# A gather-bound recommender kernel: loops written out, gathered rows scaled in place, bags summed on VectorE

## The chip, the cores and the metric

The kernel runs on one core of one Trainium2 chip. The metric is the device time of one execution in microseconds (us); the time of a version is the median of its runs.

## The reference, cut to what matters

For each of 1024 samples 32 fields of 64 numbers are made, and two attention layers and one logit are worked out over them. The change touches how the fields are made:

```python
onehot_fields = xx[onehot_i] * onehot_x[..., None]            # 20 fields
mh_fields = (xx[mh_i] * mh_x[..., None]).sum(axis=2)          # 2 fields, bags of 50 rows each
ctns_fields = ctns[..., None] * xy                            # 10 fields
y = jnp.concatenate([onehot_fields, mh_fields, ctns_fields], axis=1)
y = _attn_block(y, QW1, ...)    # Q, K, V, residual; softmax over the 32 fields; 4 heads of 32
y = _attn_block(y, QW2, ...)
out = sigmoid(y.reshape(B, -1) @ logitW.T + logitb)
```

So 120 rows of 256 bytes are looked up in xx (12500 x 64) for every sample.

## The kernel before

A unit is 16 samples, a block is two units. POOL (GpSimd) gathers the rows of a block with 30 indirect DMAs, each of one row for each of the 128 partitions: 5 slots of single fields and 25 of bags. The block's slots are two chunks of 15; each chunk has a semaphore of its own (`gathered`). Rows lie in two buffers (`rows`), and the gathers of a block wait until the chunk of the block before last that lies in their buffer has been scaled (`chunk_done`). The indices of a block are copied into `idx_now` first (`idx_ready`).

VectorE (DVE) scales a chunk (L572, `scaled <- rows, x_all`) once it has landed; behind a block's second chunk it folds 12 bag slots onto 12 others (L578) and copies indices (L583). TensorE (PE) puts the fields of a unit into `ps_y`: the continuous fields as a matmul of `xy_wide` with `ctns_diag` (L301), the single fields as 5 matmuls with slices of the identity (L308), the bags as 13 accumulating matmuls with `bag_sum` (L286). ScalarE (ACT) copies `ps_y` to `y1` (L530).

Then each layer runs: projections (L315, L322), K spread on ACT (L456), Q biased on DVE for the first layer (L623) and on ACT for the second (L447), scores (L341), maximum, shift, exponential, sum, reciprocal, product `normed` (L590 to L604), transposes (L617, or L610 and ACT's L485), attention (L356), residual (L330), relu (L491). `weigh` and `logit` (L628, L635) take the result in.

The order on each engine is written by hand in its `step(i)`: layer 1 of unit i, layer 2 of unit i-1, the end of layer 2 of unit i-2, and the making of the fields of unit i+1; DVE's step scales chunk i+2. Steps -1 to 2 and 55 to 65 are written out, the 52 between them are a loop of 13 trips of four units (`run_units`, on PE, ACT and DVE), in which waits and slices are reckoned through registers (`Unit`, `wait`, `bass.ds`). POOL has a loop of its own over pairs of blocks. Before the steps DVE makes the constants, `ctns_diag` (L691: 10 x 10240, the continuous inputs spread over a diagonal) among them.

Of the kernel before, what the change touches and what calls it, by code (L numbers as in the profile page):

```python
# [29 lines left out]
CONT = 10  # L31
BAG = 50
# [14 lines left out]

FOLD = MH_SLOTS // 2
BAG_SLOTS = (*range(OH_SLOTS, OH_SLOTS + FOLD), *range(OH_SLOTS + 2 * FOLD, SLOTS))
COLS = UNIT * FIELDS  # L50
GROUP = 4
GROUPS = UNIT // GROUP
GROUP_COLS = GROUP * FIELDS
OUT_COLS = SAMPLES // P

EARLY = (0, SAMPLES - BLOCK, 0)
LATE = (SAMPLES - BLOCK, BLOCK, OUT_COLS)
DMA = 16
LOOP_FIRST = 3
LOOP_UNITS = 4  # L60
LOOP_TRIPS = 13


class Unit:


    def __init__(self, base, offset, quarter=None):
        self.base, self.offset, self.quarter_base = base, offset, quarter

    def __add__(self, k):  # L70
        return Unit(self.base, self.offset + k, self.quarter_base)

    def number(self):
        return self.offset if self.base is None else self.base + self.offset

    def quarter(self):

        n = self.offset // 4
        return n if self.base is None else self.quarter_base + n

    def mod(self, k):
        return self.offset % k

    def inside(self, first, last):

        return self.base is not None or first <= self.offset <= last

    def is_number(self, n):

        return self.base is None and self.offset == n  # L90


def wait(engine, semaphore, unit, k):

    if unit.base is not None:
        engine.wait_ge(semaphore, unit.base + (unit.offset + k))
    elif unit.offset + k > 0:
        engine.wait_ge(semaphore, unit.offset + k)


def run_units(engine, first, last, one):

    loop_end = LOOP_FIRST + LOOP_UNITS * LOOP_TRIPS
    for n in range(first, LOOP_FIRST):
        one(Unit(None, n))
    with engine.Fori(0, LOOP_TRIPS) as trip:
        base = engine.snap(trip * LOOP_UNITS)
        for r in range(LOOP_UNITS):
            one(Unit(base, LOOP_FIRST + r, trip))
    for n in range(loop_end, last + 1):  # L110
        one(Unit(None, n))


def build(nc, a, out):
    with ExitStack() as ctx:  # L115
# [14 lines left out]
        ctns_t = sb("ctns_t", [CONT, SAMPLES])  # L130
        xy_wide = sb("xy_wide", [CONT, P])
# [9 lines left out]

        ctns_diag = sb("ctns_diag", [CONT, SAMPLES * CONT])

        bag_sum = sb("bag_sum", [P, MULTI * BLOCK])


        idx_now = [sb(f"idx_now{b}", [P, SLOTS], I32) for b in range(2)]
        rows = [sb(f"rows{b}", [P, SLOTS, EMB]) for b in range(2)]
        scaled = [sb(f"scaled{b}", [P, SLOTS, EMB]) for b in range(2)]
# [34 lines left out]
        layer_loaded = sem("layer_loaded")  # L184
        idx_step = sem("idx_step")
        idx_ready = sem("idx_ready")
        gathered = [[sem(f"gathered{b}{c}") for c in range(2)] for b in range(2)]
        consts_ready = sem("consts_ready")
        chunk_done = sem("chunk_done")
        bag_folded = sem("bag_folded")  # L190
        y_out = sem("y_out")
        y1_ready = sem("y1_ready")
# [25 lines left out]

        pe_gate = sem("pe_gate")
        pool_gate = sem("pool_gate")  # L220
# [16 lines left out]
        def _(sp):  # L237
# [4 lines left out]
            sp.dma_start(logit_w[:, :], a["logit_w"]).then_inc(layer_loaded, DMA)  # L242
            for n, part in enumerate((EARLY, LATE)):

                sp.wait_ge(answer_ready, n + 1)
                first, count, _ = part
                sp.dma_start(out[first:first + count].rearrange("(p n) -> p n", n=OUT_COLS),
                             of_part(answer, part)).then_inc(stored, DMA)
            sp.wait_ge(stored, 2 * DMA)

        @block.gpsimd
        def _(pool):
            def gather_block(parity, n, free):

                for c in range(2):
                    if c == 0:

                        pool.wait_ge(idx_ready, n + 1)
                    if free is not None:
# [9 lines left out]
            gather_block(0, 0, None)  # L269
            gather_block(1, 1, None)  # L270
            with pool.Fori(1, BLOCKS // 2) as pair:  # L271
                two = pool.snap(pair * 2)
                four = pool.snap(pair * 4)
                gather_block(0, two, four - 3)
                gather_block(1, two + 1, four - 1)

        @block.tensor
        def _(pe):
            def bags_in(u):

                half = UNIT * u.mod(2)
                parity = u.mod(4) // 2
                to = ps_y[0:EMB, :].rearrange("p (s f) -> p f s", f=FIELDS)[:, ONEHOT:ONEHOT + MULTI]
                sums = bag_sum[:, :].rearrange("p (f s) -> p f s", f=MULTI)[:, :, half:half + UNIT]
# [3 lines left out]
                last.then_inc(y_out, 1)  # L288

            def fields_in(u):  # L290

                half = UNIT * u.mod(2)
                parity = u.mod(4) // 2

                pe.wait_ge(bag_folded, (u.quarter() * 2 + parity) + 1)

                wait(pe, y1_ready, u, 0)
                y = ps_y[:, :].rearrange("p (s f) -> p s f", f=FIELDS)

                first = u.number() * (UNIT * CONT)  # L300
                nc.tensor.matmul(y[:, :, ONEHOT + MULTI:],  # L301
                                 xy_wide[:, :],
                                 ctns_diag[:, bass.ds(first, UNIT * CONT)].rearrange("p (s c) -> p s c", c=CONT),
                                 start=True, stop=True)
                picks = ident[:, :].rearrange("p (q s) -> p q s", s=BLOCK)[:, :, half:half + UNIT]
                for t in range(OH_SLOTS):
                    fields = y[0:EMB, :, t:ONEHOT:OH_SLOTS].rearrange("p s q -> p q s")
                    nc.tensor.matmul(fields, scaled[parity][:, t, :], picks, start=True, stop=True)  # L308

            def layer_input(n, u):  # L310
                return (y1, y2)[n][u.mod(2)]
# [14 lines left out]
            def residual(n, u):  # L326


                wait(pe, relu_done[n], u, 0)
                nc.tensor.matmul(ps_o[n][:, :], (w1, w2)[n][:, 3, :], layer_input(n, u)[:, :], start=True, stop=False)  # L330

            def scores(n, u):


                wait(pe, q_ready[n], u, 1)
# [101 lines left out]
        def _(act):  # L437
# [56 lines left out]
            def step(i):  # L494
# [16 lines left out]
                if leaves:  # L511
                    spread(i + -2)
# [233 lines left out]
```

## Time and profile before

| | |
|---|---|
| median of 3 runs | 1304.35 us (1304.0 to 1306.69) |
| span of the profiled execution, first to last instruction | 1305.5 us |
| PE, matmuls | 1007.8 us busy, 77% |
| POOL | 941.7 us busy, 72% |
| DVE | 854.8 us busy, 65% |
| ACT | 818.4 us busy, 63% |
| DMA | mean 26 GB/s |

The profile is of one execution; its device time is given by its span alone, which lies within the three runs and 1.15 us above their median. Busy time is that of instructions on the engine; the time that an engine's sequencer takes between them counts as idle. Times in the views are from the start of the span.

### The profile page before, as it was taken

How to read it: one execution, taken by the hardware profiler on the slowest of the kernel's cores; microseconds unless marked ns; L12 is line 12 of the kernel's file. 1: busy time of each engine (PE TensorE's matmuls, PEld its weight loads, DVE VectorE, ACT ScalarE, POOL GpSimd, SP SyncE). 2: the span in 40 equal slices, each digit the busy share in tenths (PEclk: the TensorE clock that was granted, in tenths of full speed). 3: DMA queues.
4: the chain of work that ended last, by engine and by line, in shares of the span. 5: the costliest groups of instructions: out<-in, count | busy, mean ns of one | idle time of the engine just before them, and what ended most of it. 6: DMA issues, size and time to landing. Idle time of an engine off the chain costs nothing.

```text
span 1305.5 us, 30351 instructions
## 1 busy us (share of the span) xinstructions
PE 1007.8 (77%) x12448; PEld 673.6 (52%) x12448; DVE 854.8 (65%) x1303; ACT 818.4 (63%) x1283; POOL 941.7 (72%) x964
## 2 busy tenths in 40 slices
PE   0168878878887887888878878878878887787886
PEld 0135555545555554555555555545555554554554
DVE  6136666766766676676666667666766766676675
ACT  0046576677667666766765776676667667666666
POOL 7777777777777777777777777777777777777700
PEclk9989988999998899999998999999999899989998
DMA  3211111211112211122122111121111211121100
GB/s 57 26 25 28 27 27 26 26 26 26 26 26 26 25 26 26 26 26 26 26 26 26 25 26 26 25 26 26 26 26 26 26 26 25 26 27 26 28 2 2
DMA packets 32016, 33.50 MB, mean 26 GB/s; under 512 B 16038, under 2 KB 16166, under 8 KB 31984
## 3 DMA queue, kind: packets, MB, share of 16 engines
q0 software_dynamic: 30720, 31.52, 17.7%
q1 hardware_dynamic: 792, 1.40, 0.4%
q8 instruction: 25, 0.41, 0.1%
q10 hardware_dynamic: 472, 0.11, 0.0%
q14 instruction: 7, 0.06, 0.0%
HBM read 32.96 MB, written 0.00 MB: 25 GB/s over the span
## 4 chain that ended last, share of the span: by engine, by line
POOL 71%; issue 24%; PE 2%; DVE 1%; ACT 1%; DMA 0%; POOLq 0%; ACTq 0%
POOL rows L264 71%; PE ps_o L356 1%; ACT k_diag L456 1%; PE ps_s L341 0%; PE ps_k L315 0%; DMA idx_raw<-in_idx 0%; PE ps_y L369 0%; DVE at_diag L617 0%; PE ps_v L322 0%; DMA rows<-in_xx,idx_now 0%; PE ps_o L330 0%; POOLq L271 0%; PE ps_q L315 0%; PE ps_y L286 0%; POOLq L115 0%
## 5 line engine op out<-in xcount | busy, mean ns | idle before, releaser
L264 POOL DMA_INDIRECT rows<-in_xx,idx_now x960 | 941.5, 981 | 298.4 <-issue 292.2
L456 ACT ACTIVATE k_diag<-ps_k,bias 32x512 f32<-32x512 f32 x512 | 347.2, 678 | 47.7 <-PE ps_k L315 42.5
L572 DVE TENSOR_TENSOR scaled<-rows,x_all 128x960 f32<-128x960 f32 x64 | 74.5, 1163 | 259.3 <-DMA rows<-in_xx,idx_now 259.3
L356 PE MATMUL ps_o<-at_diag,v 128*32 128x128 f32 x4096 | 153.2, 294 | 101.9 <-issue 101.9
L530 ACT ACTIVATE y<-ps_y 64x512 f32<-64x512 f32 x64 | 37.8, 591 | 287.8 <-PE ps_y L286 287.7
L341 PEld LDWEIGHTS ps_s<-k_diag,qt 128*32 128x32 f32 x4096 | 115.1, 117 | 157.6 <-issue 156.1
L341 PE MATMUL ps_s<-k_diag,qt 128*32 128x128 f32 x4096 | 151.3, 292 | 46.7 <-ACT k_diag L456 45.6
L617 DVE STREAM_TRANSPOSE at_diag<-normed 32x512 f32<-32x512 f32 x256 | 179.9, 703 | 4.8
L356 PEld LDWEIGHTS ps_o<-at_diag,v 128*32 128x32 f32 x4096 | 117.4, 117 | 120.9 <-issue 118.5
L322 PEld LDWEIGHTS ps_v<-w,y 128*128 128x128 f32 x1024 | 135.5, 193 | 62.6 <-issue 62.6
L590 DVE TENSOR_REDUCE row_max<-ps_s 128x16 f32<-128x512 f32 x128 | 88.0, 688 | 115.4 <-PE ps_s L341 115.4
L485 ACT ACTIVATE at_diag<-turned 32x512 f32<-32x512 f32 x256 | 160.5, 627 | 3.8
L315 PE MATMUL ps_k<-y,w 128*128 128x512 f32 x256 | 158.7, 705 | 2.9 <-ACT y L530 2.0
L330 PE MATMUL ps_o<-y,w 128*128 128x512 f32 x256 | 151.8, 677 | 0.9 <-ACT z L491 0.9
L301 PE MATMUL ps_y<-ctns_diag,xy_wide 10*128 (+1 forms) x128 | 36.2, 364 | 140.8 <-DVE scaled L578 140.8
L322 PE MATMUL ps_v<-w,y 128*128 128x128 f32 x1024 | 135.9, 276 | 0.0
L315 PE MATMUL ps_q<-y,w 128*128 128x512 f32 x256 | 133.9, 605 | 0.0
L469 ACT ACTIVATE probs<-shifted 128x512 f32<-128x512 f32 x128 | 80.3, 627 | 52.9 <-DVE shifted L594 50.9
L286 PEld LDWEIGHTS ps_y<-bag_sum,scaled 128*64 128x64 f32 x1664 | 105.4, 142 | 15.2 <-issue 15.2
L286 PE MATMUL ps_y<-bag_sum,scaled 128*64 128x32 f32 x1664 | 112.5, 227 | 0.0
L600 DVE TENSOR_REDUCE row_sum<-probs 128x16 f32<-128x512 f32 x128 | 87.2, 682 | 21.8 <-ACT probs L469 14.3
L301 PEld LDWEIGHTS ps_y<-ctns_diag,xy_wide 10*128 10x128 f32 x128 | 19.9, 194 | 150.4 <-issue 132.7
(42 smaller groups left out, 902.7 us busy)
## 6 DMA issues: line engine op xcount, KB each, us to landing
rows<-in_xx,idx_now POOLq DMA_INDIRECT x960
idx_raw<-in_idx SPq DMA_DIRECT2D x1, 480.0 KB, 4.0
x_all<-in_x SPq DMA_DIRECT2D x1, 480.0 KB, 5.8
w<-in_w SPq DMA_DIRECT2D x1, 256.0 KB, 5.7
w<-in_w SPq DMA_DIRECT2D x1, 128.0 KB, 5.8
ident<-in_ident ACTq DMA_DIRECT2D x1, 64.0 KB
ctns_t<-in_ctns_t ACTq DMA_DIRECT2D x1, 40.0 KB
xy_wide<-in_xy ACTq DMA_DIRECT2D x1, 2.5 KB
```

The source lines that it names most:

```text
L264: pool.indirect_dma_start(rows[parity][:, t, :], None, a["xx"], bass.IndirectOffsetOnAxis(ap=idx_now[parity][:, t:t + 1].bitcast(U32), axi ...
L286: last = nc.tensor.matmul(to, scaled[parity][:, t, :], sums, start=t == BAG_SLOTS[0], stop=t == BAG_SLOTS[-1])
L315: nc.tensor.matmul((ps_q, ps_k)[j][:, :], (w1, w2)[n][:, j, :], layer_input(n, u)[:, :], start=True, stop=True).then_inc((q_out, k_out)[j] ...
L322: last = nc.tensor.matmul(ps_v[:, c], layer_input(n, u)[:, c], (w1, w2)[n][:, 2, :], start=True, stop=True)
L330: nc.tensor.matmul(ps_o[n][:, :], (w1, w2)[n][:, 3, :], layer_input(n, u)[:, :], start=True, stop=False)
L341: last = nc.tensor.matmul(ps_s[n][j * FIELDS:(j + 1) * FIELDS, g * HD:(g + 1) * HD], qt[n][:, s * FIELDS:(s + 1) * FIELDS], k_diag[n][:, s ...
L356: last = nc.tensor.matmul(ps_o[n][r, g * GROUP_COLS:(g + 1) * GROUP_COLS], v[n][:, g * HD + h * ATT:g * HD + (h + 1) * ATT], at_diag[n][:, ...
L456: last = nc.scalar.activation(to, by_key(ps_k)[r], ACT.Identity, bias=bias[r, 4 * n + 1:4 * n + 2])
L485: last = nc.scalar.activation(to, by_key(turned)[r], ACT.Copy)
L590: nc.vector.tensor_reduce(row_max[n][:, :], by_key(ps_s[n]), AX.X, ALU.max).then_inc(max_done[n], 1)
L600: nc.vector.tensor_reduce(row_sum[n][:, :], by_key(probs[n]), AX.X, ALU.add).then_inc(sum_done[n], 1)
L617: last = nc.vector.transpose(to, by_key(normed[n])[r])
```

## The change

The loops go: PE, ACT, DVE and POOL have all steps written out, with waits on constants, and `Unit` and `run_units` go. The 960 gathers stay. They read their indices from `idx_all` itself, so `idx_now` and its copies go. Rows lie in a ring of three buffers, and a block's gathers wait for the bag matmuls of the block three before (`y_out`). The chunk is scaled in place. The bags of a chunk (10 slots, then 15) are summed by a reduction on DVE, which leaves PE two matmuls instead of 13 for them. The continuous fields are products on DVE of `xy_t` and of values that SP loads, broadcast to 64 partitions, one block at a time; `ctns_diag` and its matmul go, and ACT copies 22 fields instead of 32 from `ps_y`. The Q bias of layer 1 moves from DVE to ACT, behind the K spread.

The diff at its core:

```diff
@@ SyncE
+            for b in range(BLOCKS):
+                wait(sp, ctns_done, 2 * (b - RINGS) + 2)
+                sp.dma_start(ctns_b[b % RINGS][:, :],
+                             a["ctns"][b:b + 1, :].to_broadcast([EMB, BLOCK * CONT])
+                             ).then_inc(ctns_loaded[b % RINGS], DMA)
@@ GpSimd
-            def gather_block(parity, n, free):
...
-                        pool.wait_ge(idx_ready, n + 1)
...
-                        pool.wait_ge(chunk_done, free + c)
-                    pool.sem_inc(pool_gate, 1)
...
-            with pool.Fori(1, BLOCKS // 2) as pair:
...
+            for b in range(BLOCKS):
+                r = b % RINGS
                 for c in range(2):
                     if c == 0:
+                        pool.wait_ge(idx_step, 3 if b < 2 else 6)
+                        wait(pool, y_out, 2 * (b - RINGS) + 2)
                     for t in range(c * CHUNK, (c + 1) * CHUNK):
+                        col = b * SLOTS + t
                         pool.indirect_dma_start(
-                            rows[parity][:, t, :], None, a["xx"],
-                            bass.IndirectOffsetOnAxis(ap=idx_now[parity][:, t:t + 1].bitcast(U32), axis=0),
-                        ).then_inc(gathered[parity][c], DMA)
+                            rows[r][:, t, :], None, a["xx"],
+                            bass.IndirectOffsetOnAxis(ap=idx_all[:, col:col + 1].bitcast(U32), axis=0),
+                        ).then_inc(gathered[r][c], DMA)
@@ TensorE
-                for t in BAG_SLOTS:
-                    last = nc.tensor.matmul(to, scaled[parity][:, t, :], sums, start=t == BAG_SLOTS[0],
-                                            stop=t == BAG_SLOTS[-1])
+                pe.wait_ge(bag_ready, 2 * b + 2)
+                for c in range(2):
+                    last = nc.tensor.matmul(to, bag_part[b % 2][:, c, :], sums, start=c == 0, stop=c == 1)
...
-                pe.wait_ge(bag_folded, (u.quarter() * 2 + parity) + 1)
+                pe.wait_ge(scaled_done, 2 * b + 1)
...
-                nc.tensor.matmul(y[:, :, ONEHOT + MULTI:],
-                                 xy_wide[:, :],
-                                 ctns_diag[:, bass.ds(first, UNIT * CONT)].rearrange("p (s c) -> p s c", c=CONT),
-                                 start=True, stop=True)
...
+                    wait(pe, ctns_done, i + 2)
                     project(0, i + 1, 1)
@@ ScalarE
+            def looked_up(u):
+                wait(act, y_out, u + 1)
+                wait(act, o_out[0], u - 1)
+                to = y1[u % 2][0:EMB, :].rearrange("p (s f) -> p s f", f=FIELDS)[:, :, 0:LOOKED]
+                nc.scalar.activation(to, ps_y[0:EMB, 0:Y_COLS].rearrange("p (s f) -> p s f", f=LOOKED),
+                                     ACT.Copy).then_inc(y1_ready, 1)
...
                 if enters:
                     keys(0, i + 1)
+                    queries(0, i + 1)
@@ VectorE
-                nc.vector.tensor_tensor(
-                    scaled[parity][:, slots, :], rows[parity][:, slots, :],
-                    x_all[:, bass.ds(first + c * CHUNK, CHUNK)].unsqueeze(2).to_broadcast([P, CHUNK, EMB]),
-                    ALU.mult).then_inc(chunk_done, 1)
-                if c == 1:
...
-                        scaled[parity][:, OH_SLOTS + FOLD:OH_SLOTS + 2 * FOLD, :], ALU.add).then_inc(bag_folded, 1)
...
+                x = x_all[:, b * SLOTS + c * CHUNK:b * SLOTS + (c + 1) * CHUNK]
+                nc.vector.tensor_tensor(rows[r][:, slots, :], rows[r][:, slots, :],
+                                        x.unsqueeze(2).to_broadcast([P, CHUNK, EMB]),
+                                        ALU.mult).then_inc(scaled_done, 1)
+                bags = slice(OH_SLOTS if c == 0 else CHUNK, (c + 1) * CHUNK)
+                wait(dve, scaled_done, m + 1)
+                wait(dve, y_out, 2 * (b - 2) + 2)
+                nc.vector.tensor_reduce(bag_part[b % 2][:, c, :],
+                                        rows[r][:, bags, :].rearrange("p t e -> p e t"),
+                                        AX.X, ALU.add).then_inc(bag_ready, 1)
+            def continuous(u):
+                dve.wait_ge(ctns_loaded[r], (b // RINGS + 1) * DMA)
+                wait(dve, o_out[0], u - 1)
+                to = y1[u % 2][0:EMB, :].rearrange("p (s f) -> p s f", f=FIELDS)[:, :, LOOKED:]
+                ctns = ctns_b[r][:, half * UNIT * CONT:(half + 1) * UNIT * CONT]
+                nc.vector.tensor_tensor(to, ctns.rearrange("p (s c) -> p s c", c=CONT),
+                                        xy_t[:, :].unsqueeze(1).to_broadcast([EMB, UNIT, CONT]),
+                                        ALU.mult).then_inc(ctns_done, 1)
```

In DVE's step `continuous(i + 1)` stands between `weigh(i - 2)` and `shift(1, i - 1)`.

## Rows read from the trace of the kernel before

**Rows 1.** The page: the chain that ended last, share of the span by engine.

```profile
POOL 71%; issue 24%; PE 2%; DVE 1%; ACT 1%; DMA 0%; POOLq 0%; ACTq 0%
```

**Rows 2.** The gather's line: ns min/median/max, starts; its idle time, times, longest.

```profile
L264 POOL DMA_INDIRECT rows<-in_xx,idx_now x960: 940/945/11720, 6.6 to 1239.4; - x192
...
POOL rows L264 <- issue: 292.2, 959, 0.3
```

**Rows 3.** Order of time (start, duration us), DVE and POOL at the start.

```profile
5.52 0.27 DVE L676 COPY idx_now<-idx_all 128x30 int32<-128x30 int32 x2
...
18.65 10.80 DVE L691 TENSOR_TENSOR ctns_diag<-ctns_t,ident 10x10240 f32<-10x10240 f32 x1
18.69 11.72 POOL L264 DMA_INDIRECT rows<-in_xx,idx_now  x1 [0.30 <-issue]
```

**Rows 4.** Order of time, POOL, then DVE, round a scaling in the loop.

```profile
266.15 0.95 POOL L264 DMA_INDIRECT rows<-in_xx,idx_now  x1 [0.30 <-issue]
...
269.90 0.94 POOL L264 DMA_INDIRECT rows<-in_xx,idx_now  x1 [0.30 <-issue]
271.15 1.25 POOL L264 DMA_INDIRECT rows<-in_xx,idx_now  x1 [0.30 <-issue]
...
268.82 1.16 DVE L572 TENSOR_TENSOR scaled<-rows,x_all 128x960 f32<-128x960 f32 x1 [2.91 <-DMA rows<-in_xx,idx_now]
269.89 0.68 DVE L600 TENSOR_REDUCE row_sum<-probs 128x16 f32<-128x512 f32 x1
...
270.89 0.69 DVE L604 TENSOR_TENSOR normed<-probs,row_inv 128x512 f32<-128x512 f32 x1
```

**Rows 5.** Order of time round two scalings in steps written out.

```profile
1122.03 0.94 POOL L264 DMA_INDIRECT rows<-in_xx,idx_now  x1 [0.30 <-issue]
...
1124.53 1.93 POOL L264 DMA_INDIRECT rows<-in_xx,idx_now  x1 [0.30 <-issue]
...
1124.47 1.16 DVE L572 TENSOR_TENSOR scaled<-rows,x_all 128x960 f32<-128x960 f32 x1 [4.60 <-DMA rows<-in_xx,idx_now]
...
1144.71 0.94 POOL L264 DMA_INDIRECT rows<-in_xx,idx_now  x1 [0.30 <-issue]
...
1144.67 1.23 DVE L572 TENSOR_TENSOR scaled<-rows,x_all 128x960 f32<-128x960 f32 x1 [3.94 <-DMA rows<-in_xx,idx_now]
```

**Rows 6.** Order of time on POOL: first and last gathers longer by a scaling, by normed.

```profile
75.70 1.88 POOL L264 DMA_INDIRECT rows<-in_xx,idx_now  x1 [0.30 <-issue]
77.89 1.30 POOL L264 DMA_INDIRECT rows<-in_xx,idx_now  x1 [0.30 <-issue]
...
1223.83 1.19 POOL L264 DMA_INDIRECT rows<-in_xx,idx_now  x1 [0.30 <-issue]
1225.33 1.30 POOL L264 DMA_INDIRECT rows<-in_xx,idx_now  x1 [0.30 <-issue]
```

**Rows 7.** Groups by line, DVE: busy us, mean ns | idle before.

```profile
L604 DVE TENSOR_TENSOR normed<-probs,row_inv 128x512 f32<-128x512 f32 x128 | 88.6, 692 | 4.4
...
L578 DVE TENSOR_TENSOR scaled<-scaled 128x768 f32<-128x768 f32 x32 | 31.0, 970 | 1.1
...
L697 DVE TENSOR_TENSOR bag_sum<-ident 128x64 f32<-128x64 f32 x1 | 0.2, 206 | 0.0
```

**Rows 8.** Waits of DVE (us, times, longest); a load's time to landing.

```profile
DVE scaled L572 <- DMA rows<-in_xx,idx_now: 259.3, 64, 17.5
...
x_all<-in_x SPq DMA_DIRECT2D x1, 480.0 KB, 5.8
```

**Rows 9.** The chain after the last gather.

```profile
1254.49 1.08 PE ps_s L341 x32
...
1262.58 0.46 PE ps_y L301 x2
...
1265.84 1.63 PE ps_y L286 x26
...
1272.43 1.08 PE ps_s L341 x32
```

More of the change, by code:

```diff
@@ L54, with wait @@
 OUT_COLS = SAMPLES // P
+DMA = 16
 EARLY = (0, SAMPLES - BLOCK, 0)
 LATE = (SAMPLES - BLOCK, BLOCK, OUT_COLS)
[L58 to L111, printed above, removed]
+def wait(engine, semaphore, value):
+    if value > 0:
+        engine.wait_ge(semaphore, value)
 def build(nc, a, out):
@@ L140, in build @@
         ones = sb("ones", [P, 1])
[L142 removed]
         bag_sum = sb("bag_sum", [P, MULTI * BLOCK])
[L147 to L149 removed]
+        ctns_b = [sb(f"ctns_b{r}", [EMB, BLOCK * CONT]) for r in range(RINGS)]
+        rows = [sb(f"rows{r}", [P, SLOTS, EMB]) for r in range(RINGS)]
+        bag_part = [sb(f"bag_part{r}", [P, 2, EMB]) for r in range(2)]
         y1 = [sb(f"y1_{b}", [P, COLS]) for b in range(2)]
@@ L305, in fields_in @@
                 picks = ident[:, :].rearrange("p (q s) -> p q s", s=BLOCK)[:, :, half:half + UNIT]
                 for t in range(OH_SLOTS):
-                    fields = y[0:EMB, :, t:ONEHOT:OH_SLOTS].rearrange("p s q -> p q s")
-                    nc.tensor.matmul(fields, scaled[parity][:, t, :], picks, start=True, stop=True)
+                    fields = y[:, :, t:ONEHOT:OH_SLOTS].rearrange("p s q -> p q s")
+                    nc.tensor.matmul(fields, rows[b % RINGS][:, t, :], picks, start=True, stop=True)
@@ L410, in step @@
                 if in_l2:
-                    scores(1, i + -1)
+                    scores(1, i - 1)
                 if enters:
@@ L429, in _ @@
             pe.wait_ge(const_loaded, 5 * DMA)
-            pe.wait_ge(consts_ready, 13)
-            run_units(pe, -1, UNITS + 1, step)
+            pe.wait_ge(consts_ready, CONSTS)
+            for i in range(-1, UNITS + 2):
+                step(i)
             sum_channels(LATE, UNITS)
@@ L517, in step @@
                 if leaves:
-                    wait(act, weighted_done, i, -2)
-                    relu(1, i + -2, z)
+                    wait(act, weighted_done, i - 2)
+                    relu(1, i - 2, z)
                 if in_l2:
-                    keys(1, i + -1)
-                    queries(i + -1)
-                    values(1, i + -1)
+                    keys(1, i - 1)
+                    queries(1, i - 1)
+                    values(1, i - 1)
                 if enters:
-                    u = i + 1
-                    wait(act, y_out, u, 1)
-                    wait(act, o_out[0], i, 0)
-                    nc.scalar.activation(y1[u.mod(2)][0:EMB, :], ps_y[0:EMB, :], ACT.Copy).then_inc(y1_ready, 1)
+                    looked_up(i + 1)
                 if in_l2:
-                    exponential(1, i + -1)
+                    exponential(1, i - 1)
                 if in_l1:
-                    wait(act, o_out[1], i, -1)
-                    relu(0, i, y2[i.mod(2)])
+                    wait(act, o_out[1], i - 1)
+                    relu(0, i, y2[i % 2])
                 if enters:
                     keys(0, i + 1)
+                    queries(0, i + 1)
             act.wait_ge(const_loaded, 5 * DMA)
-            act.wait_ge(consts_ready, 13)
-            run_units(act, -1, UNITS + 1, step)
+            act.wait_ge(consts_ready, CONSTS)
+            for i in range(-1, UNITS + 2):
+                step(i)
             sigmoid_exp(1, LATE)
@@ L576, in chunk @@
-                if c == 1:
-                    wait(dve, chunk_done, m, 1)
-                    nc.vector.tensor_tensor(
-                        scaled[parity][:, OH_SLOTS:OH_SLOTS + FOLD, :], scaled[parity][:, OH_SLOTS:OH_SLOTS + FOLD, :],
-                        scaled[parity][:, OH_SLOTS + FOLD:OH_SLOTS + 2 * FOLD, :], ALU.add).then_inc(bag_folded, 1)
-                if c == 1 and m.inside(0, UNITS - 5):
-                    nc.vector.tensor_copy(
-                        idx_now[parity][:, :],
-                        idx_all[:, bass.ds(first + 2 * SLOTS, SLOTS)]).then_inc(idx_ready, 1)
+                b, c = divmod(m, 2)
@@ L699, in _ @@
             nc.vector.tensor_scalar(neg_logit_b[:, :], logit_b[:, :], -1.0, None, ALU.mult).then_inc(consts_ready, 1)
+            nc.vector.tensor_copy(xy_t[:, :], xy_t[:, :]).then_inc(consts_ready, 1)
             dve.wait_ge(layer_loaded, 3 * DMA)
-            dve.wait_ge(x_loaded, DMA)
-            chunk(Unit(None, 0))
-            run_units(dve, -1, UNITS + 1, step)
+            chunk(0)
+            for i in range(-1, UNITS + 2):
+                step(i)
             sigmoid(1, LATE)
```

265 lines of the change are left out of this document (122 added, 143 removed).

## The prediction

> **What bounds the kernel now.** I read the chain that ended last first. Gathers on POOL and the gaps between them are 95% of it, and no other engine has more than 2% although PE is busy for longer than POOL [rows 1]. So only two things can move the time: the pace at which POOL issues its 960 gathers, and what follows the last of them.
>
> Next the view of the gather's line. The median gather takes 0.945 us, the gaps sum to 292.2 us over 959, and none is over 0.3 us [rows 2]. An undisturbed gather thus costs 0.945 + 0.305 = 1.25 us, and 960 of them 1199.5 us. From the first start, 6.6, to the end of the last, 1239.4 + 0.95, is 1233.7 us. The difference of 34 us is in gathers that took longer: 941.5 us busy against 960 x 0.945 = 907.2 [rows 2]. There is no waiting in the gaps, also not where the loop turns.
>
> What makes a gather long? I laid POOL and DVE beside one another in order of time. A gather of 11.72 us starts at 18.69, while DVE builds ctns_diag from 18.65 to 29.45 [rows 3]: it ends 0.95 us after DVE does. The gather of 1124.53 takes 1.93 us; the scaling beside it began 0.06 earlier and ended at 1125.63, so the gather ended 0.83 after it [rows 5]. The gather of 271.15 takes 1.25 us beside normed, 270.89 to 271.58 [rows 4]. All long gathers fit one rule: if a DVE instruction that reads two SBUF tensors began more than about 0.045 us before the gather, and still runs 0.13 us into it, the gather waits for its end and then needs 0.815 us more. If DVE starts later than that, neither is hurt beyond some 0.05 us: at 1144.67 the scaling begins 0.04 before a gather (1144.71), the gather takes 0.94, and the scaling 1.23 instead of 1.16 [rows 5]. Reductions and transposes lie over gathers all the time and lengthen none (row_sum 269.89 to 270.57 over the gather of 269.90) [rows 4].
>
> The 34 us split by this rule into 10.8 (ctns_diag), 0.8 (the first gather, behind the wrapping of the indices), 17.0 in 81 gathers behind normed (the first at 77.89, the last at 1225.33), and only 5.6 in seven gathers behind the 64 scalings, the first at 75.70 and the last at 1223.83 [rows 3, 6].
>
> Why so few behind the scalings, the longest of these instructions? A scaling starts when the chunk's last gather has landed. The second gather after that one starts 2.50 us after it. The decision falls at 2.455: a scaling that starts sooner blocks that gather for almost its whole length, one that starts later fits between two accesses (1.16 against 1.25). In the loop the scaling starts 2.48 to 2.77 us after the last gather (52 chunks, one of them a straggler at 3.38, mean of the others 2.61; at 268.82 it is 2.67 after 266.15) [rows 4], and none but the straggler hits. In the steps written out before and after the loop it starts 2.34 to 2.52 us after (11 chunks, one of them a straggler at 2.97, mean of the others 2.45; at 1124.47 it is 2.44 after 1122.03) [rows 5]. Of the 11 that have gathers behind them five hit in full and one in part. The rows show only the later start, some 0.15 us. The code gives the likely reason: in the loop x_all and the waits are addressed through registers (`bass.ds(first + ...)`, `wait`), which DVE has to work out first; written out there is nothing to work out.
>
> **The change, part by part.** *ctns_diag goes.* One gather gets back 11.72 - 0.945 = 10.8 us [rows 3]. Nothing takes its place: the memsets at its side read no SBUF tensor.
>
> *Index copies go.* Two copies stand between the wrap and the first gather (5.52 to 5.79), and the wrap of the other blocks moves forward with them, so the first gather starts and ends earlier: -0.3 us [rows 3].
>
> *All scalings are written out.* This is the large term. 63 scalings have gathers behind them. Taking the 64 measured landing times and the written-out start behind each, 31 fall below 2.455; the 11 written-out chunks give five or six. I take one half: 32 hits. A hit costs the scaling's length less what passes before the access: 0.88 to 0.99 in the full hits, 0.94 on average [rows 5, 6]. 32 x 0.94 = 30 us against 5.6 now: +24 us. Bounds: 20% hit (12 us, +6), 80% hit (47 us, +42).
>
> *The fold goes, a reduction comes.* The fold (0.97, 32 times) also reads two tensors, but always starts right after the scaling, inside a gather, and hit none [rows 7]. The reductions read one. A reduction of 512 elements takes 0.68 and a product of 512 0.69 [rows 4, 7]; so I take 0.82 for 640 elements and 1.16 for 960, by the scaling's row. A stride of 256 bytes within them is in no row; at worst I double them. They push normed(0) back by 0.82 + 0.04 in the first chunk of a block and 0.2 in the second. For an unblocked first chunk normed then ends just before the access (3.64 against 3.88 after the scaling would start in step with a gather); for the second it still hits, by about 0.1, or 0.3 after a blocked scaling. With normed(1) as now and the continuous product beside it, I get 15 us where normed has 17.0: -2 us (bounds -7, +5).
>
> *The continuous fields.* 64 products of 64 x 160, nearest rows 0.21 (64 elements) and 0.69 (512) [rows 7]: 0.3 us each, too short to hit for more than 0.1. The 32 broadcast loads of 1,280 bytes per partition are asked for three blocks ahead, some 38 us a block, where 480 KB take 5.8 us to land [rows 8]: hidden. On SP only the first output store is queued behind them, and its answer comes much later.
>
> *POOL's new wait* is for the second unit of block b-3. That unit has left about 25 us after block b-3 was gathered, the gather of b starts 75 us after: nothing. Behind it on POOL only gathers are queued.
>
> *Queries to ACT, bags to two matmuls.* In the paced part these lie in slack. DVE waits 259.3 us for gathers over 64 chunks, 4.1 us each [rows 8]. ACT gets 0.69 before the scores, DVE 0.2 to 1.2 in the reduction and 0.3 in the product, less 0.7 for the queries: at most 2.5 us of the 4.1. If this cover were gone each step would cost its excess 63 times.
>
> *After the last gather* there are 63.7 us. The path from the last scaling (1241.82) to the next scores (1254.49) gets the longer reduction, the product and the queries: 0.2 + 0.3 + 0.6 = +1.1. The step after it (1254.49 to 1272.43) runs on PE and loses the bag matmuls, 1.63 less some 0.13, and ctns_diag's, 0.46; but then ACT's own order (shift, exponential, relu, keys) holds it after some 1.45, and the queries take 0.6: -0.8 [rows 9]. Sum +0.3, between -2 and +3.
>
> **The sum.** 1305.5 - 10.8 - 0.3 + 24 - 2 + 0.3 = 1316.7 us. The profiled span is 1.15 above the median of the runs, so the prediction is 1315.5 for the median, slower by 0.9%.
>
> **Rule and row.** The trace shows overlap without harm: 55 of 63 scalings lie over gathers and cost them nothing that counts [rows 4, 6]. The Trainium skill (GPSIMD Engine Reference, section Specifications) says that GpSimd's SBUF interface is shared with VectorE and contended by VectorE instructions with two SBUF inputs. Read as contention at every overlap, each of 63 scalings would cost a gather up to its 1.16 us, so the new kernel would spend 73 us there; by the rows it is the order of the two starts that decides.
>
> The gaps show the loop's turn costing nothing, none above 0.3 [rows 2]. The Trainium skill (Runtime: NRT & Kernel Launch, section Instruction fetch mechanics) says that a taken branch breaks sequential prefetch and that kernels prefer unrolling; by that rule unrolling would gain, by the rows it gains nothing on POOL.
>
> **Rivals.**
> - *The scalings stay out of the way* (faster). Landing varies by 0.2 us, and if in the new kernel it is 0.05 or more later (loads of ctns or code in front of it), few hit. Break-even is at 5.6 + 10.8 + 0.3 + 2 - 0.3 = 18.4 us of hits, 20 of 63. With five hits the time is 1315.5 - 27 x 0.94 = 1290 us. For it: the loop's chunks. Against: five full hits in the 11 written-out chunks. 0.20.
> - *Nearly all hit* (80% or more; for it: the mean of the written-out starts, 2.45, lies right at the decision, so that landings 0.05 earlier put nearly all below it; against: 31 of 64 landings measured): 1315.5 + 18 x 0.94 = 1332 us or more. 0.10.
> - *Compute becomes the bound*: the reductions with strides much slower than a row suggests, or engines starved of code now that nothing loops. One us per step over the slack would give 1315.5 + 63 = 1378. For it: a step after the last gather takes 17.9 us against 19.1 paced [rows 9]. 0.05.
> - *Hits balance the gain*, 18 to 23 of them: within 0.2% of before. 0.06.
> - The forecast: 24 to 45 hits, 1308 to 1328 us. 0.59.
>
> Changes under 0.2% (2.6 us) can't be told from none in this kernel. Slower: 0.59 + 0.10 + 0.05 = 0.74; same 0.06; faster 0.20. The range of 8 in 10 takes in part of the first rival: 1294 to 1333.
>
> **What would show it.** The line view of the gather: median 0.945 unchanged, busy time from 941.5 to about 953, nothing above 2 us at the start. In the time order, gathers of 1.8 to 1.9 us some 32 times at the second gather after a chunk's last, each beside a scaling that began up to 0.15 before it; the scaling 2.34 to 2.52 us after that gather's start. POOL gaps still 0.3. DVE's wait for gathers still 2 us or more per chunk. The prediction is wrong if long gathers are few (landing moved), if POOL waits on anything, or if DVE no longer waits for gathers.

## The result and the profile after

The changed kernel takes 1313.8 us in the median of 7 runs (1308.9 to 1315.4), the one before 1304.6 in 7 runs beside it: a ratio of 1.0059, 95% interval 1.0043 to 1.0075, so 0.6% slower, about 8 us by that ratio (the medians themselves are 9.2 apart). In a later set of runs the ratio was 1.0128 (1.0095 to 1.0161). Forecast were 1315.5 us and a ratio of 1.0085. The profiled execution took 1314.8 us by its time and spans 1313.0.

The page's chain, the gather's line, and DVE's groups by line and shape (busy us, mean ns | idle before), to be set beside [rows 1], [rows 2] and [rows 7, 8]:

```profile
span 1313.0 us, 26671 instructions
...
POOL 72%; issue 23%; PE 2%; ACT 1%; DVE 1%; DMA 0%; POOLq 0%; ACTq 0%
```

```profile
L213 POOL DMA_INDIRECT rows<-in_xx,idx_all x960: 940/944/1938, 5.5 to 1245.1; - x192
...
  issue: 292.2, 959
```

```profile
L507 DVE TENSOR_TENSOR rows<-rows,x_all 128x960 f32<-128x960 f32 x64 | 75.2, 1175 | 178.5 <-DMA rows<-in_xx,idx_all 178.5
L514 DVE TENSOR_REDUCE bag_part<-rows 128x64 f32<-128x960 f32 x32 | 58.1, 1814 | 1.1
...
L514 DVE TENSOR_REDUCE bag_part<-rows 128x64 f32<-128x640 f32 x32 | 40.0, 1250 | 1.1
...
L527 DVE TENSOR_TENSOR y<-ctns_b,xy_t 64x160 f32<-64x160 f32 x64 | 19.8, 310 | 0.1
```

POOL still sets the end. The median gather and the gaps are what they were. What changed is which gathers are long: the longest is now 1.94 us and not 11.7, and there are more long ones (105 by the table below, against 91). One chunk in order of time, POOL, then DVE (start, duration):

```profile
485.32 0.95 POOL L213 DMA_INDIRECT rows<-in_xx,idx_all  x1 [0.30 <-issue]
486.57 0.94 POOL L213 DMA_INDIRECT rows<-in_xx,idx_all  x1 [0.30 <-issue]
487.82 1.91 POOL L213 DMA_INDIRECT rows<-in_xx,idx_all  x1 [0.30 <-issue]
490.03 0.94 POOL L213 DMA_INDIRECT rows<-in_xx,idx_all  x1 [0.30 <-issue]
491.28 1.33 POOL L213 DMA_INDIRECT rows<-in_xx,idx_all  x1 [0.30 <-issue]
...
487.75 1.16 DVE L507 TENSOR_TENSOR rows<-rows,x_all 128x960 f32<-128x960 f32 x1 [1.68 <-DMA rows<-in_xx,idx_all]
488.95 1.24 DVE L514 TENSOR_REDUCE bag_part<-rows 128x64 f32<-128x640 f32 x1
...
491.10 0.69 DVE L548 TENSOR_TENSOR normed<-probs,row_inv 128x512 f32<-128x512 f32 x1
```

The chunk's last gather starts at 485.32. Its rows are scaled from 487.75, 2.43 us later and 0.07 before the gather of 487.82, which then ends at 489.73, 0.82 after the scaling. The reduction lies over the gather of 490.03 and does not lengthen it; normed, begun before 491.28, costs that one 0.39.

To sort the long gathers I took, for each one more than 0.04 us over 0.945, the DVE instruction that ran 0.13 us into it (all rows of both engines in order of time). Count and time in us:

| behind | before | after | forecast |
|---|---|---|---|
| ctns_diag | 1, 10.8 | - | - |
| scalings | 8, 5.7 | 38, 27.4 | 32, 30 |
| normed and continuous product | 81, 17.0 | 65, 14.0 | 15 |
| wrapping of indices | 1, 0.8 | 2, 0.8 | 0.8 |
| last gather's end to the span's end | 65.1 | 66.9 | 65.4 |
| first gather's start | 6.6 | 5.5 | 6.3 |

(The eighth scaling of before cost 0.05; the prediction counted seven.)

The two gathers beside the wrapping of indices don't fit the prediction's rule as it is worded. DVE's instruction there reads one SBUF tensor and not two, and still the gather waits. The second, which ends 0.81 us after that instruction:

```profile
7.17 1.35 POOL L213 DMA_INDIRECT rows<-in_xx,idx_all  x1 [0.30 <-issue]
...
7.08 0.63 DVE L495 TENSOR_SCALAR idx_all<-idx_wrap 128x900 int32<-128x900 int32 x1
```

So two SBUF inputs are not the only case that holds a gather. These instructions come only at the start, and they leave the account of the steps as it is.

### The profile page after: what moved, and what is told of

Same layout as the page of the kernel before. It is cut to its first block, busy times and chain, and to the rows that moved or that the text cites. A ratio compares the mean times of both kernels' runs of the same rounds, so it can differ in the third digit from the quotient of the medians.

```text
span 1313.0 us, 26671 instructions
## 1 busy us (share of the span) xinstructions
PE 958.8 (73%) x10912; PEld 605.0 (46%) x10912; DVE 882.7 (67%) x1301; ACT 845.9 (64%) x1347; POOL 948.5 (72%) x964
## 4 chain that ended last, share of the span: by engine, by line
POOL 72%; issue 23%; PE 2%; ACT 1%; DVE 1%; DMA 0%; POOLq 0%; ACTq 0%
POOL rows L213 72%; ACT at_diag L418 1%; ACT k_diag L389 1%; PE ps_k L248 0%; PE ps_o L287 0%; PE ps_s L273 0%; PE ps_y L300 0%; DMA idx_raw<-in_idx 0%; DVE shifted L538 0%; DVE row_max L534 0%; PE ps_q L248 0%; DMA rows<-in_xx,idx_all 0%; DVE at_diag L561 0%; DVE bag_part L514 0%; ACT y L424 0%
## 5 line engine op out<-in xcount | busy, mean ns | idle before, releaser
L213 POOL DMA_INDIRECT rows<-in_xx,idx_all x960 | 948.3, 988 | 297.3 <-issue 292.2
L287 PE MATMUL ps_o<-at_diag,v 128*32 128x128 f32 x4096 | 183.8, 335 | 207.0 <-DVE at_diag L561 118.3
L287 PEld LDWEIGHTS ps_o<-at_diag,v 128*32 128x32 f32 x4096 | 142.4, 133 | 228.2 <-issue 227.6
L248 PE MATMUL ps_k<-y,w 128*128 128x512 f32 x256 | 196.4, 859 | 2.8 <-ACT y L432 1.9
L507 DVE TENSOR_TENSOR rows<-rows,x_all 128x960 f32<-128x960 f32 x64 | 75.2, 1175 | 178.5 <-DMA rows<-in_xx,idx_all 178.5
L248 PEld LDWEIGHTS ps_q<-y,w 128*128 128x128 f32 x256 | 62.6, 244 | 91.2 <-issue 91.2
L514 DVE TENSOR_REDUCE bag_part<-rows 128x64 f32<-128x640 f32 x64 | 98.1, 1532 | 2.2
L548 DVE TENSOR_TENSOR normed<-probs,row_inv 128x512 f32<-128x512 f32 x128 | 88.6, 692 | 4.4
L538 DVE TENSOR_TENSOR shifted<-ps_s,row_max 128x512 f32<-128x512 f32 x128 | 88.5, 691 | 4.4
L380 ACT ACTIVATE qt<-ps_q,bias 128x512 f32<-128x512 f32 x128 | 88.0, 687 | 3.2
```

The lines of the kernel that those rows point to most:

```text
L213: pool.indirect_dma_start(rows[r][:, t, :], None, a["xx"], bass.IndirectOffsetOnAxis(ap=idx_all[:, col:col + 1].bitcast(U32), axis=0),).th ...
L248: nc.tensor.matmul((ps_q, ps_k)[j][:, :], (w1, w2)[n][:, j, :], layer_input(n, u)[:, :], start=True, stop=True).then_inc((q_out, k_out)[j] ...
L287: last = nc.tensor.matmul(ps_o[n][r, g * GROUP_COLS:(g + 1) * GROUP_COLS], v[n][:, g * HD + h * ATT:g * HD + (h + 1) * ATT], at_diag[n][:, ...
L514: nc.vector.tensor_reduce(bag_part[b % 2][:, c, :], rows[r][:, bags, :].rearrange("p t e -> p e t"), AX.X, ALU.add).then_inc(bag_ready, 1)
L538: nc.vector.tensor_tensor(by_key(shifted[n]), by_key(ps_s[n]), over_keys(row_max[n]), ALU.subtract).then_inc(shift_done[n], 1)
L548: nc.vector.tensor_tensor(by_key(normed[n]), by_key(probs[n]), over_keys(row_inv[n]), ALU.mult).then_inc(norm_done[n], 1)
```

## The experiments

Each ratio is to the kernel before in runs of the same set on the same chip, with the 95% interval. The kernel before took 1309.6 us in one of these sets, 1311.7 in the next and 1304.8 in that of the last ctns_diag run, while most expectations in us were worked out from 1304.6; so the ratios are what compares. Theory A is the prediction's: a gather waits for a DVE instruction with two SBUF inputs if that one was there first, and the written-out steps start the scalings early enough for it. The other letters name the rivals of the expectation in which they stand. A hit is a gather that a DVE instruction lengthens, and a scaling that lies over gathers without lengthening one is no hit.

**Writing the steps out, alone.** In the kernel before:

```diff
-    for n in range(first, LOOP_FIRST):
-        one(Unit(None, n))
-    with engine.Fori(0, LOOP_TRIPS) as trip:
-        base = engine.snap(trip * LOOP_UNITS)
-        for r in range(LOOP_UNITS):
-            one(Unit(base, LOOP_FIRST + r, trip))
-    for n in range(loop_end, last + 1):
+    for n in range(first, last + 1):
         one(Unit(None, n))
```

> One part of the change alone: in the kernel before, the steps of PE, ACT and DVE are written out, with nothing else changed (POOL keeps its loop, ctns_diag and the folds stay). Theory A (the order of the two starts): the scalings start about 0.02 us after the landing instead of 0.12 to 0.27, so a third to more than half of 63 hit a gather at 0.94 us each; busy time of the gathers rises from 941.5 to between 960 and 975 us, and the time is about 1328 us (1320 to 1338). Theory B (the long gathers of the changed kernel come from its other parts: reductions, broadcast loads, the ring): nothing hits that did not hit before, and the time stays at 1304 (1302 to 1307).

Measured: 1350.5 us, ratio 1.0316 (1.0277 to 1.0355), 41 us slower; 1.018 (1328 us) was expected, 1338 at most. The gather's group by line:

```profile
L257 POOL DMA_INDIRECT rows<-in_xx,idx_now x960 | 982.1, 1023 | 298.5 <-issue 292.4 <-DVE idx_now L669 6.1
```

982.1 against 941.5 [rows 2]. 53 gathers are long behind scalings, 41.6 us in all, 36 us more than before; the rest moved by 4. Theory B is out: this one edit, which takes away no work but register arithmetic, makes the long gathers by itself. It was dearer than theory A's range, since in this trace 41 scalings start under 2.455 us after their last gather, and not half of 64.

**The scaling later, first attempt.** In the changed kernel:

```diff
+                dve.wait_ge(x_loaded, DMA)
                 dve.wait_ge(gathered[r][c], (b // RINGS + 1) * CHUNK * DMA)
```

> In the changed kernel a wait that has long been met is put in front of the wait for the gathers, so that the latter becomes an instruction of its own ahead of the scaling; in the trace of before such a scaling (the first) started 0.13 us after the landing instead of 0.02. Theory A: scalings start at 2.45 to 2.62 us after the chunk's last gather, nearly all past the decision at 2.455; only those whose rows land late still hit. Long gathers behind scalings fall from 38 (27 us) to some 12 to 16 (5 to 8 us), and the time is 1290 us (1285 to 1298). Theory B (contention by overlap, whatever the order): as before the edit, 1314.

Measured: 1308.6 us, ratio 0.9979 (0.9956 to 1.0001). The expectation was missed: the scaling started 0.09 us after the landing and not 0.13, the landings of this trace were themselves 0.05 earlier (median 2.39 us after the gather's start, 2.445 in the profile after), and 30 scalings still hit, 22.9 us. Between it and the changed kernel this run decides nothing.

**The changed kernel again.**

> The changed kernel itself, on the chip of the next ones, as their yardstick. Theory A: where rows land some 0.05 us earlier, as in the last two traces of written-out kernels (median 2.39 to 2.40 us after the gather's start against 2.445), more scalings begin ahead of a gather: 38 to 50 hits, 1314 to 1324 us. If the landings don't matter, 1314 as before.

Measured: 1328.6 us, ratio 1.0128, above the 1314 to 1324 us expected. The trace has landings at 2.41 in the median and 54 hits, 39.4 us; the first has 2.445 and 38, and at most 50 were expected. Of the scalings whose rows landed in time 33 hit in full, against 22 in the first trace, and 24 chunks landed late, against 18. The spans of the two traces of the same code differ by 11.8 us, and the gather's busy time by more, 13.6 (948.3 against this):

```profile
L213 POOL DMA_INDIRECT rows<-in_xx,idx_all x960 | 961.9, 1002 | 297.4 <-issue 292.3 <-DVE idx_all L495 5.2
```

**The scaling later, large enough.** In the changed kernel:

```diff
                 dve.wait_ge(gathered[r][c], (b // RINGS + 1) * CHUNK * DMA)
+                nc.vector.memset(pause[:, :], 0.0).then_inc(paused, 1)      # pause is 128 x 64
+                wait(dve, paused, m + 1)
```

> In the changed kernel a memset of 64 columns on DVE stands between the landing and the scaling, which waits for it: 0.11 us and two hand-overs, so the scaling starts 0.16 to 0.19 us after the landing and not 0.02. Theory A: the edit that came out too small in the run before (the scaling started 0.09 after the landing, and 30 still hit) is now large enough: of scalings whose rows land in time none hits; the 16 to 20 whose rows land late still hit in part, 6 to 10 us. The time is 20 to 25 us under that of the changed kernel on this chip although DVE has more to do. Theory B (overlap counts, or DVE's load): the same or 1 us more than the changed kernel.

Measured: 1295.1 us, ratio 0.9868 (0.9839 to 0.9897); 33 us under the changed kernel in the same set, by adding an instruction to DVE; 20 to 25 were expected, from a yardstick with fewer hits than the 54 it had. A chunk in order of time, POOL, then DVE:

```profile
481.79 0.94 POOL L215 DMA_INDIRECT rows<-in_xx,idx_all  x1 [0.30 <-issue]
483.04 0.95 POOL L215 DMA_INDIRECT rows<-in_xx,idx_all  x1 [0.30 <-issue]
484.29 0.95 POOL L215 DMA_INDIRECT rows<-in_xx,idx_all  x1 [0.30 <-issue]
485.55 0.94 POOL L215 DMA_INDIRECT rows<-in_xx,idx_all  x1 [0.30 <-issue]
...
484.24 0.11 DVE L507 MEMSET pause<- 128x64 f32 x1 [1.64 <-DMA rows<-in_xx,idx_all]
484.39 1.16 DVE L511 TENSOR_TENSOR rows<-rows,x_all 128x960 f32<-128x960 f32 x1
```

Without the memset the scaling would have started about 484.24, 0.05 before a gather. It starts at 484.39, 0.10 into it, and ends at 485.55 as the next one starts: all four gathers take 0.945. Of 64 scalings none starts under 2.52 us. Of the 18 hits that stay (11.1 us), 16 are of chunks whose rows landed late; in the other two the rows landed in time, and DVE was still busy with `shifted`, so that memset and scaling came late.

**One input in PSUM.** In the changed kernel:

```diff
+                wait(dve, x_copied, m + 1)
-                x = x_all[:, b * SLOTS + c * CHUNK:b * SLOTS + (c + 1) * CHUNK]
+                x = ps_s[0][:, 0:CHUNK]
...
+            def copy_x(m):                       # in DVE's step, ahead of chunk(i + 2)
+                wait(dve, shift_done[0], m - 1)
+                wait(dve, scaled_done, m)
+                nc.vector.tensor_copy(ps_s[0][:, 0:CHUNK], x_all[:, m * CHUNK:(m + 1) * CHUNK]).then_inc(x_copied, 1)
```

> In the changed kernel the 15 factors of a chunk are copied to PSUM before the chunk lands, and the scaling reads them there, so that it reads one tensor of SBUF. Theory A: no gather waits for a scaling, at whatever time it starts; 27 us go, and with them most of what normed costs right behind a hit (some 6 us): 1282 us (1278 to 1289). Theory C (a long DVE instruction on rows that are being gathered is what hurts, or the broadcast operand, not where the operands lie): 38 long gathers as before, 1314 or slightly more for the copies.

Measured: 1290.1 us, ratio 0.9839 (0.9803 to 0.9875). Not one of 64 scalings lengthens a gather, though 36 start under 2.455. POOL, then DVE, in order of time:

```profile
482.87 0.95 POOL L214 DMA_INDIRECT rows<-in_xx,idx_all  x1 [0.30 <-issue]
...
482.75 1.15 DVE L509 TENSOR_TENSOR rows<-rows,ps_s 128x960 f32<-128x960 f32 x1 [1.96 <-DMA rows<-in_xx,idx_all]
```

It starts 0.12 before the gather, as the costly ones did, and the gather takes 0.95. Theory C is out: length, rows and broadcast are the same; where the second operand lies decides. The ratio is that of the expectation (1282 over 1304.6 is 0.983), but by luck in part. In us the run lies just above its range (1278 to 1289): weighted, which had hit nothing, now hits 14 gathers for 6.7 us, and normed costs 8.1 us where the expectation, 6 us under the 11.2 of the changed kernel, left it some 5; against that the kernel before stood 5 us higher in this set. That the hits in front had set the phase of weighted and normed against the gathers is the likely reason, and was not tested.

**Normed and the continuous factors too.** The reciprocal writes `ps_s[n][:, 32:48]` and normed reads it there; `xy_t` is copied to `ps_s[0]` in each step and read there.

> As the last, and the reciprocal of the softmax sum and the factors of the continuous fields are in PSUM too, so that of the instructions that lie over the gathers only weighted reads two tensors of SBUF. Theory A: gathers all take 0.945 us, busy time 907 to 909 us, the last gather ends at about 1205 and the time is 1272 us (1268 to 1277). Rival: with gathers this fast the compute steps are the bound (DVE waited 178 us for rows in the changed kernel, 2.8 per chunk; this takes away 0.65 and adds 0.4 for copies), POOL is ahead and DVE's wait for rows goes: 1278 or more.

Measured: 1281.1 us, ratio 0.9778 (0.9745 to 0.9811). Normed lengthens nothing and the continuous product at most one gather, by 0.07; 25 gathers are long behind weighted, 9.4 us. The expectation had left it out; its ratio was 0.975.

**And logit_w.** It is copied to `ps_s[0][:, 96:128]` in each step, and weighted reads it there.

> As the fifth kernel, with logit_w in PSUM as well, so that no instruction of DVE that lies over a gather in the steps reads two SBUF tensors. In the trace of the fifth kernel 25 gathers are long behind weighted, 9.4 us in all, and none behind anything else in the steps. Theory A: these go, nothing else appears, and the time is 9.4 us less: 1271 us or 0.9715 of before (0.969 to 0.975). Rival: other work takes their place, or the copies (one more, 0.1 us) cost a step its slack: 1278 or more.

Measured: 1273.3 us, ratio 0.9703 (0.9679 to 0.9728), as expected (0.969 to 0.975) and the fastest of all, 38 us under the kernel before and 55 under the changed one, both in the same set.

```profile
L216 POOL DMA_INDIRECT rows<-in_xx,idx_all x960 | 906.6, 944 | 297.4 <-issue 292.3 <-DVE idx_all L499 5.1
...
L512 DVE TENSOR_TENSOR rows<-rows,ps_s 128x960 f32<-128x960 f32 x64 | 73.9, 1154 | 116.6 <-DMA rows<-in_xx,idx_all 115.7
```

906.6 is 960 x 0.944. Only the first two gathers are long, beside the wrapping of indices. DVE still waits 1.8 us for each chunk, so POOL's own pace is the bound.

**ctns_diag, first attempt.** In the kernel before:

```diff
+            nc.vector.tensor_copy(ps_q[0:CONT, 0:CONT], ident[0:CONT, 0:CONT]).then_inc(ident_copied, 1)
+            dve.wait_ge(ident_copied, 1)
             nc.vector.tensor_tensor(
                 ctns_diag[:, :].rearrange("p (s c) -> p s c", c=CONT),
...
-                ident[0:CONT, 0:CONT].unsqueeze(1).to_broadcast([CONT, SAMPLES, CONT]),
+                ps_q[0:CONT, 0:CONT].unsqueeze(1).to_broadcast([CONT, SAMPLES, CONT]),
```

> In the kernel before, the 10 x 10 of the identity is copied to PSUM and the instruction that builds ctns_diag reads it there; all else as before. Theory A: that instruction takes as long as before (10.8 us), but the tenth gather takes 0.945 us and not 11.72, so the last gather ends 10.8 us sooner, and the time is 10.8 us (9 to 12.5) under that of before. Theory B (the long gather at 18.7 us comes of the size or the start of DMA traffic): no change.

Measured: 1308.5 us, ratio 0.9974 (0.9957 to 0.9991). Theory A's 10.8 us did not come, and a gather is long all the same: not the tenth (18.84), as before, but the eleventh, which the expectation of the next run calls the tenth. POOL, then DVE:

```profile
18.84 0.94 POOL L265 DMA_INDIRECT rows<-in_xx,idx_now  x1 [0.30 <-issue]
20.09 10.66 POOL L265 DMA_INDIRECT rows<-in_xx,idx_now  x1 [0.30 <-issue]
...
18.98 10.81 DVE L694 TENSOR_TENSOR ctns_diag<-ctns_t,ps_q 10x10240 f32<-10x10240 f32 x1
29.72 0.21 DVE L700 TENSOR_TENSOR bag_sum<-ident 128x64 f32<-128x64 f32 x1
```

The tenth had started 0.14 ahead of ctns_diag, so that it says nothing. The eleventh ends at 30.75, 0.82 after bag_sum and 0.96 after ctns_diag. The two are nearly the same moment, so this alone tells nothing; the next run separates them.

**Nothing behind ctns_diag.** As the last, with bag_sum and the negated bias moved in front of it.

> The run with ctns_diag built from PSUM did not free the tenth gather: it took 10.66 us (9.71 beyond the usual) and ended 0.82 after bag_sum, the short instruction with two SBUF inputs that stands right behind ctns_diag and waits for nothing. Here bag_sum and the negated bias are made before ctns_diag, so that only waits follow it on DVE. Theory E (the instruction behind, already handed to the engine, takes the port while the one before it still runs): the tenth gather takes 0.945 us, the last ends 9.7 to 10.8 sooner than in the kernel before, time 10 us less, ratio 0.992. Theory F (ctns_diag holds the port itself, though one of its inputs is in PSUM): the gather is long again, 10.4 to 10.8 us, ending 0.82 after ctns_diag, and the ratio is 0.997 to 1.001.

Measured: 1295.8 us, ratio 0.9935 (0.9917 to 0.9954), theory E's 0.992 within the interval. POOL, then DVE:

```profile
18.84 0.99 POOL L265 DMA_INDIRECT rows<-in_xx,idx_now  x1 [0.31 <-issue]
20.13 0.94 POOL L265 DMA_INDIRECT rows<-in_xx,idx_now  x1 [0.30 <-issue]
...
27.62 0.94 POOL L265 DMA_INDIRECT rows<-in_xx,idx_now  x1 [0.30 <-issue]
28.87 3.01 POOL L265 DMA_INDIRECT rows<-in_xx,idx_now  x1 [0.30 <-issue]
...
19.18 10.81 DVE L698 TENSOR_TENSOR ctns_diag<-ctns_t,ps_q 10x10240 f32<-10x10240 f32 x1
29.91 1.14 DVE L573 TENSOR_TENSOR scaled<-rows,x_all 128x960 f32<-128x960 f32 x1
```

Seven gathers pass beside ctns_diag undisturbed. The eighth, at 28.87, is long, and ends 0.83 after the first scaling (31.05), which starts only at 29.91, a full 1.0 after the gather. By then the first chunk had landed: DVE's wait for it ended at 27.6. So, in these two traces, an instruction whose waits are met takes the port while the one in front still runs. Theory E holds twice in this one, with nothing ready behind ctns_diag and then with the scaling, and theory F is out. In the step's own code nearly every DVE instruction waits for the result of the one in front, which is why the simple rule had fitted.

**The stride of the reductions.** In the changed kernel the reductions sum neighbours as they lie; the bag fields are therefore not the reference's.

```diff
-                                        rows[r][:, bags, :].rearrange("p t e -> p e t"),
+                                        rows[r][:, bags, :].rearrange("p t e -> p (t e)").rearrange("p (e t) -> p e t", e=EMB),
```

> In the changed kernel the reductions of the bags read the same number of elements in the order in which they lie (so sums of 10 or 15 neighbours, not the bags' sums: the continuous and the single fields are right, the bag fields are not those of the reference). Theory A: the stride of 256 bytes is what makes them 1.25 and 1.81 us instead of the 0.82 and 1.16 that I took; without it they take 0.8 to 0.85 and 1.1 to 1.2 us. Rival: the form with an outer dimension of 64 costs, not the stride: 1.25 and 1.8 again. The time moves by less than 10 us either way, as normed comes earlier against the gathers.

Measured: 1308.3 us in one run, with the kernel before at 1308.6 in one. The two shapes, by line:

```profile
L514 DVE TENSOR_REDUCE bag_part<-rows 128x64 f32<-128x960 f32 x32 | 36.9, 1153 | 1.1
L514 DVE TENSOR_REDUCE bag_part<-rows 128x64 f32<-128x640 f32 x32 | 26.2, 820 | 1.1
```

1.15 and 0.82, just the sizes that the prediction took without a stride; the stride adds 0.66 and 0.43.

**What makes rows land late.** In the changed kernel only the first three loads of ctns are issued and their values used for all later blocks; the continuous fields of those are left out in that sense.

```diff
-            for b in range(BLOCKS):
+            for b in range(RINGS):
                 wait(sp, ctns_done, 2 * (b - RINGS) + 2)
...
-                dve.wait_ge(ctns_loaded[r], (b // RINGS + 1) * DMA)
+                dve.wait_ge(ctns_loaded[r], DMA)
```

> In the changed kernel only the first three of the 32 broadcast loads of ctns are issued, and the later blocks take the values of these again (the continuous fields of the later blocks are left out in that sense). 18 of 64 chunks landed over 0.15 us late in the changed kernel, 2 in the one before. Theory A (code that the written-out engines fetch, packets of 16 KB that take 1 us of one DMA engine, makes them late): still 12 to 20 late, long gathers behind scalings 35 to 45. Theory D (the broadcast loads do it): 2 to 5 late.

Measured: 1311.9 us in one run; 16 chunks late, 35 hits. The loads don't do it. The kernel before has 2 late chunks with its loops and 13 with its steps written out, without such loads; so it is the written-out steps. Against the packets in the traces, all 18 late chunks of the changed kernel, all 16 here and all 13 there had a packet of code in flight between the start of the last gather and its landing; of the 46, 48 and 51 in time it was 20, 21 and 16. The queues of the changed kernel show the packets (in the page of before this queue had 25 and 0.41 MB):

```profile
q8 instruction: 86, 1.41, 0.5%
```

That a packet of code delays the rows is argued from this coincidence; no run took the packets away alone.

## Why the prediction was right

- *POOL's pace and the gathers behind DVE bound the kernel*: right. Every run's time followed the sum of long gathers; with them gone the gather's busy time is 960 times its median.
- *ctns_diag, -10.8*: right in size; the tenth gather takes 0.94. The mechanism was incomplete: the hold lasts until what stands ready behind such an instruction has ended too, bag_sum then (29.38 to 29.59, and the gather ended at 30.41).
- *First gather, -0.3*: it starts 1.1 us earlier. The indices landed 0.2 earlier and the copies took 0.3; the other 0.6 lies between DVE's last instruction for it and the gather (0.85 us before, 0.29 after), which the prediction took as unchanged. Why it shrank stays open.
- *Scalings, +24*: right in its mechanism, shown by the steps written out alone (+41 us), by the delay (-33) and by PSUM (no hit of 64). The measured term is +21.7, from another mix: 38 hits instead of 32, but 23 in full and 15 in part, 0.72 us each instead of 0.94. Of the parts 14 come from late landings, 18 of 64 where I drew on the 2 in the trace of before. The prediction did not see that frequency, so that the closeness of the term is in part luck: 22 full hits of rows in time instead of 32 are 9 us less, and 15 hits of late rows, 14 of them in part, bring 6 us back.
- *Normed and product, -2*: -3.0. The reductions that it leaned on took 1.25 and 1.81 instead of 0.82 and 1.16, inside the doubling allowed.
- *Compute stays in slack*: right. DVE's wait for rows fell from 259.3 to 178.5 us, 2.8 a chunk.
- *After the last gather, +0.3*: +1.8, within its bounds. Not taken apart further; the reductions are 0.65 longer than assumed once there, and the granted clock of that stretch is 0.86 against 0.89.
- *The sum*: 1305.5 - 1.1 (start) - 10.8 + 21.7 - 3.0 + 1.8 - 1.1 (the base gather, 0.944 for 0.945) = 1313.0.

The rule itself was too narrow: the first two gathers wait for instructions that read one SBUF tensor (0.8 us in all, as much as the one gather of before, so that the sum does not show it).

The rival "nearly all hit" was closer than its 0.10: the later set's trace has 54 hits, more than its 80% of 63, and the ratio there is 1.0128 against the rival's 1.021. The two traces differ in how early rows land, 0.04 us in the median, and in how many land late; what sets either from run to run stays open.

## What to carry to other kernels

Where GpSimd's indirect DMAs are the bound, lay them beside VectorE's instructions in order of time: a mean gather well above the median meant here that VectorE held gathers back, and the instruction that ended some 0.8 us before the long gather did was nearly always the one. Put one operand of VectorE's two-input products into PSUM where a bank is free for it, here worth 55 us or 4% of the changed kernel; if none is free, let a short instruction separate the landing from the product. An edit that only makes an engine start sooner, like writing a loop out, can cost more than it saves when the start falls ahead of another engine's access.

## What the runs showed of the hardware

- A VectorE product with two SBUF inputs holds an indirect DMA's start until its end if it began more than about 0.045 us ahead of it (up to 0.99 us of a 1.16 us product). One with an input in PSUM held nothing: 0 of 64 scalings hit, though 36 start early enough to. The Trainium skill (GPSIMD Engine Reference, section Specifications) names VectorE instructions with two SBUF inputs, or in a 2-port mode, as those that contend; on two inputs these runs agree, with the addition that it depends on who is first. Two integer TENSOR_SCALAR instructions with one SBUF input held a gather as well (0.4 us each), so two inputs are not the only case; whether they ran in such a mode no run shows.
- In two cases the port was taken when the waits were met and not when the instruction started: the gather of 28.87 waited for a scaling that began at 29.91, and that of 20.09 for bag_sum, begun at 29.72. Weighted, ready behind four transposes of 32 partitions, does not do this: in the trace with 25 hits behind it, gathers that start in the 0.5 us ahead of it take 0.945. The Trainium skill (VectorE: DVE Perf Modes, section Two Vector instructions with no wait between them) says that an instruction is held until all earlier ones end when its inputs start in another group of 32 partitions than those before. Weighted follows a transpose of partitions 96 to 127, bag_sum and the scaling follow ctns_diag on the same first group, so this fits; no run tested it.
- A reduction of fp32 with a stride of 256 bytes takes 1.5 to 1.6 times as long as one over neighbours (1.81 against 1.15 us for 960 elements, 1.25 against 0.82 for 640).
- The same kernel was 0.6% slower than before in one set of runs and 1.3% in another; the medians of its gathers' landings differed by 0.04 us between the two traces, and its hits were 38 and 54.
